# Middle-layer steps and scale rows moved behind a tile's weighted sums, in a four-layer attention kernel on one core

## The chip, the cores and the metric

One core of a Trainium2 chip runs the whole program. Its engines are TensorE (PE, with its weight loads as PEld), VectorE (DVE), ScalarE (ACT), GpSimd (POOL) and SyncE (SP), each with an instruction stream of its own; they meet in semaphores. The metric is the device time of one execution in microseconds, as the median of several runs.

## The reference, cut to what matters

The input is four images of 64 x 64 pixels with 128 channels. Four layers follow each other.

- Layer 0: two 3 x 3 convolutions, a gate, and causal attention over the 4096 pixels of each image.
- Layers 1 and 3 are the same attention over positions. Cut down:

```
q = x regrouped to (channels, positions)           # per image
energy[i, j] = sum_c q[c, i] q[c, j] / (|q_i| |q_j|)
attn = softmax(energy)                             # over j
out[c, i] = gamma * sum_j q[c, j] attn[i, j] + x
```

- Layer 2, the middle layer, works on rows of pixels:

```
left  = x @ (W_left + W_eq) + b;  gate = sigmoid(x @ W_gate + b)
right = sum over a row of (x @ W_right + b)
out   = layer_norm((left * right * gate) @ W_out + b_out + x)
```

## The kernel before

All matrix products are done in three parts (high x high, high x low, low x high), so every operand of TensorE has a high and a low half; the copy on ScalarE makes the high one, a subtraction on VectorE or POOL the low one.

Layer 0 runs first. Layers 1 to 3 run in one loop over 256 tiles n. LAYERS lists eight passes y = 0 to 7: an attention layer (1 or 3) for one image each. A pass has PER = 32 tiles, called slots t = 0 to 31 here: two halves of positions i (`ih`), and in each KT = 16 blocks j of 128 positions. In tile n TensorE does

1. `energy(n)`: scores of block j against 1024 positions, into a pair of PSUM banks. Where the block's mirror image has been kept, 4 or 8 transposes take the place of 6 or 12 matmuls; all eight slots from 16 to 23 are mirrored in full;
2. what `turn_first(n)` names, if anything;
3. `apply(n-2)`: the weighted sums of tile n-2, 12 matmuls into four accumulator banks (4 to 7);
4. what `turn_last(n)` names, if anything.

ScalarE does for tile n the exponentials (L929, L932, L933), then the turn of the first kind, then the copy `Ph` (L939, which waits until `apply(n-2)` has released the buffer), then the turn of the last kind. VectorE does the turn of the first kind, the subtraction `Pl` (L1357, behind `Ph`), then the turn of the last kind. In slots 1 and 17 both also empty the four accumulators (`evacuate`, L947 and L1170) ahead of `Ph` and `Pl`. `apply(n)` needs `Ph` and `Pl` of n.

The turns, by kind: "qt" transposes the next pass's positions (L668; copies on ScalarE, subtractions L1111 on VectorE), "rd" spreads their inverse norms (L453 on `rd`), "z" spreads the rows of scales gamma/sum (L453 on `gz`): VectorE multiplies the emptied accumulators `stash` by them (L1152, four times), VectorE (L1156) and POOL (L1474) add them into the image. `gz` is made by `scale_factors` at the end of slot 23 or the start of slot 0. Four of the passes (y = 1, 2, 5, 6) also host the middle layer of the image of the pass before: "ra" and "rb" the row sums (L686 on `xpart`, which VectorE reduces in L1163), "pt" a transpose (L698; high and low half `th`, `tl` L1220), "lg" left and gate (six matmuls; `ug` L1177 and L1181 on VectorE), and "oo" the outputs: transposes of the last group's output (L712) and the product of this group's (three matmuls); ScalarE moves that to `ot_sb` (L975), VectorE adds it to the image (L1187) and does the layer norm (L1190, L1196, L1201), POOL ends it.

Two PSUM pairs (banks 0-1 and 2-3) serve energies and turns alternately, in the order of the list ORDER. Each item takes the pair of the item two places earlier, and `pair_free` makes TensorE wait for whatever reads that one last: for "e" the exponentials, for "qt" the subtractions L1111, for "z" the four multiplications, for "pt" `tl`, for "lg" `ug`, for "oo" the copy to `ot_sb` and the addition L1187. In slots 2 and 3 ORDER reads e, z, e, qt: the positions take the pair of the scales. In slots 22 to 25 of a hosting pass it reads e, oo, lg, e, qt, pt, e, z, lg, e, oo.

Of the kernel before, what the change touches and what calls it, by code (L numbers as in the profile page):

```python
# [31 lines left out]
KT = NPOS // P  # L32
# [78 lines left out]
NL = len(LAYERS)  # L111
PER = 2 * KT
NT = NL * PER
# [8 lines left out]
def hosted(y):  # L122

    return batch(y - 1) if 1 <= y < NL and LAYERS[y - 1][0] == 1 else None
# [19 lines left out]
L2_START = [6, 8, 11, 13, 16, 18, 21, 23]  # L144
OUT_STEP = [10, 12, 15, 17, 20, 22, 25, 27, 30]


def turn_first(n):

    y, t = divmod(n, PER)  # L150
    if y < NL:
        if y >= 1 and t in (0, 3):
            return ("qt", y, 2 + t // 3)
        if y >= 1 and t == 5:
            return ("rd", y, 1)
        if t == 24:
            return ("z", y, 0)
        if y + 1 < NL and t in (23, 26):
            return ("qt", y + 1, (t - 23) // 3)
        if y + 1 < NL and t == 28:  # L160
            return ("rd", y + 1, 0)
        if hosted(y) is not None:
            if t == 4:
                return ("ra", hosted(y), 0)
            if t == 6:
                return ("rb", hosted(y), 0)
            if t in OUT_STEP:
                return ("oo", hosted(y), OUT_STEP.index(t))
    if t == 2 and y >= 1:
        return ("z", y - 1, 1)  # L170
    return None


def turn_last(n):

    y, t = divmod(n, PER)
    if y < NL and hosted(y) is not None:
        if t in L2_START:
            return ("pt", hosted(y), L2_START.index(t))
        if t - 1 in L2_START:  # L180
            return ("lg", hosted(y), L2_START.index(t - 1))
    return None


def pair_slots():

    order = []
    for n in range(NT + 3):
        order += [item for item in (("e", 0, n) if n < NT else None, turn_first(n), turn_last(n)) if item]
    return order  # L190


# [5 lines left out]
def build_program(nc, x, W1, b1, W2, b2, Wq, bq, Wk, bk, Wv, bv, W3, b3, gamma1,  # L198
# [3 lines left out]
    with ctx:  # L202
# [238 lines left out]
        def _(pe):  # L441
# [277 lines left out]
            def turn(item):  # L719
                kind, y, i = item  # L720
                pair = pair_free(item)
                if kind == "qt":
                    positions(y, 2 * i, pair)
                    positions(y, 2 * i + 1, pair + 1)
                elif kind == "rd":
                    inverse_norms(y, i, pair)
                elif kind == "z":
                    scales(y, i, pair)
                elif kind == "ra":
                    row_sums(y, pair)  # L730
                elif kind == "rb":
                    right_sums(y, pair)
                elif kind == "pt":
                    pair_transposed(y, i, pair)
                elif kind == "lg":
                    left_and_gate(y, i, pair)
                elif kind == "oo":
                    outputs(y, i, pair)
# [111 lines left out]
            for n in range(NT + 3):  # L850
                if n < NT:
                    energy(n)
                if n == 0:
                    attend(NG - 1, lc(NG - 1))
                if n == 1:
                    attention_out(NG - 1)
                if turn_first(n):
                    turn(turn_first(n))
                if n == 2:
                    pe.wait_ge(S["o_ready"], NG)  # L860
                if 2 <= n < NT + 2:
                    apply(n - 2)
                if turn_last(n):
                    turn(turn_last(n))


        @block.scalar
        def _(act):
# [80 lines left out]
            def turn(item):  # L949
                kind, y, i = item  # L950
                pair = PAIR[item]
                g = GROUPS * y + i
                if kind == "qt":
                    positions_high(y, 2 * i, pair)
                    positions_high(y, 2 * i + 1, pair + 1)
                elif kind == "rd":
                    normalised_high(y, i)
                elif kind == "rb":
                    act.wait_ge(S["rs_mm"], y + 1)
                    if y >= 1:  # L960
                        act.wait_ge(S["u_ready"], GROUPS * y)
                    for r in range(R):
                        a(rs2[:, :, r], psum[:, pair, 0:H], ACT.Identity, scale=0.5, bias=bias[:, BR:BR + 1]).then_inc(S["rs_ready"], 1)
                elif kind == "pt":
                    act.wait_ge(S["p_mm"], g + 1)
                    act.wait_ge(S["gt_mm"], g)
                    a(TH[:], psum[:, pair, :], ACT.Copy).then_inc(S["th2_ready"], 1)
                elif kind == "lg":
                    act.wait_ge(S["gt_mm"], g + 1)
                    act.wait_ge(S["g_ready"], g)  # L970
                    a(sg[:], psum[:, pair + 1, :], ACT.Tanh, scale=0.5, bias=bias[:, BG:BG + 1]).then_inc(S["sg_ready"], 1)
                elif kind == "oo" and i < GROUPS:
                    act.wait_ge(S["o_mm"], g + 1)
                    act.wait_ge(S["ot_mm"], g)
                    a(oT[:], psum[:, pair, :], ACT.Identity, bias=bias[:, BO:BO + 1]).then_inc(S["ot_ready"], 1)  # L975

            def gated_high(b, f):
                g = GROUPS * b + f
                act.wait_ge(S["g_ready"], g + 1)
                act.wait_ge(S["o_mm"], g)  # L980
                a(Gh[:], ug[:], ACT.Copy).then_inc(S["gh_ready"], 1)
# [57 lines left out]
            for n in range(NT + 3):  # L1039
                if n < NT:  # L1040
                    exponential(n)
                if n == 0:
                    attention_high(NG - 1)
                if turn_first(n):
                    turn(turn_first(n))
                if n % KT == 1 and n > 1:
                    evacuate(n // KT - 1)
                if n < NT:
                    exponential_high(n)
                if turn_last(n):  # L1050
                    turn(turn_last(n))
                kind, b, f = turn_last(n - 1) or (None, 0, 0)
                if kind == "lg":
                    gated_high(b, f)


        @block.vector
        def _(dve):
# [288 lines left out]
            for n in range(NT + 3):  # L1347
                y, t = divmod(n, PER)
                if t == 0 and y >= 1:
                    scale_factors(y - 1, 1)  # L1350
                if turn_first(n):
                    turn(turn_first(n))
                if n % KT == 1 and n > 1:
                    evacuate(n // KT - 1)
                if n < NT:
                    dve.wait_ge(S["ph_ready"], n + 1)
                    tt(Pl[:, n % 2], pexp[:, n % 2], Ph[:, n % 2].bitcast(F32), ALU.subtract).then_inc(S["pl_ready"], 1)  # L1357
                if n == 0:
                    pixels_out(NG - 1)
                if turn_last(n):  # L1360
                    turn(turn_last(n))
                if t == 23 and y < NL:
                    scale_factors(y, 0)
                if t == 26 and y < NL and LAYERS[y][0] == 1:
                    sum_rows(y, 0)
                if t == 2 and y < NL and hosted(y) is not None:
                    sum_rows(y - 1, 1)
# [3 lines left out]
        def _(gp):  # L1371
# [79 lines left out]
            def normalised_low(y, i):  # L1451

                for q in (2 * i, 2 * i + 1):
                    gp.wait_ge(S["xnh_ready"], 8 * y + 2 * q + 1)
                    xs = slice(q * CHUNK, (q + 1) * CHUNK)
                    tt(XNL[:, 0, xs], xn[:, 2 * q % 4], XNH[:, 0, xs].bitcast(F32), ALU.subtract).then_inc(S["xnl_pool"], 1)
# [42 lines left out]
            for n in range(NT + 3):  # L1499
                y, t = divmod(n, PER)  # L1500
                if n < NT:
                    keep_tiles(n)
                kind, k, i = turn_first(n) or (None, 0, 0)
                if kind == "rd":
                    normalised_low(k, i)
                elif kind == "z":
                    add_rows(k, i)
                kind, k, i = turn_first(n - 1) or (None, 0, 0)
                if kind == "qt" and i % 2 == 1:
                    inverse_norm(k, i // 2)  # L1510
                elif kind == "oo" and i >= 1:
                    scale_norm(k, i - 1)
                kind, k, i = turn_last(n - 1) or (None, 0, 0)
                if kind == "lg":
                    gated_low(k, i)


POOL_IDENT = 2
# [41 lines left out]
```

## Time and profile before

| | |
|---|---|
| median of 3 runs | 2706.69 us (2704.45 to 2707.81) |
| the profiled execution | 2698.28 us; span from first to last instruction 2696.6 us |
| mean granted TensorE clock | 0.988 |
| TensorE busy | 2597.8 us, 96% |
| VectorE busy | 1356.1 us, 50% |
| ScalarE busy | 1231.9 us, 46% |
| GpSimd busy | 551.4 us, 20% |

Busy time is the union of an engine's instructions. Matmuls are pipelined: the next one starts before the last has ended, so the start of an instruction and the start of the next one tell more than its length. A row of the timeline gives start, duration, engine, line, operation, output and inputs, and in brackets how long the engine had been idle and what ended that.

### The profile page before, as it was taken

Reading aid. Unit: us, or ns where it says so; the run is one execution under the profiler, and the core shown is the slowest. Engines: PE = TensorE matmul, PEld = TensorE weight load, DVE = VectorE, ACT = ScalarE, POOL = GpSimd, SP = SyncE. Lnnn points to the kernel's source line nnn. Section 1 sums busy time; section 2 is a strip of 40 time slices with the busy share of each in tenths; the row PEclk is TensorE's granted clock in tenths of the full one; section 3 lists DMA queues with packets and bytes.
Section 4 is the critical chain, followed back from the end, with each engine's and each line's share of the span. In section 5 each row is a group of like instructions: output and inputs, shape, how many; then the busy total and the mean of one; then the engine's idle time right before and its main releaser. Section 6 shows DMA issues by size and latency. Waiting matters only on the chain. (4 is left out here: it accounts for less than half of the span.)

```text
span 2696.6 us, 34169 instructions
## 1 busy us (share of the span) xinstructions
PE 2597.8 (96%) x13224; PEld 1874.6 (70%) x13224; DVE 1356.1 (50%) x2147; ACT 1231.9 (46%) x2022; POOL 551.4 (20%) x567
## 2 busy tenths in 40 slices
PE   8999999999999999879999999999999999999998
PEld 7765556655665566435888778788888887887886
DVE  3355625563455524555255565563443646746623
ACT  3234443344234432354455555554555545545543
POOL 3110011100111010001112442442111224434311
PEclk9999999999999999978999999999999999999999
DMA  3000000000000000300000000001010000000001
GB/s 94 20 24 20 16 24 24 24 13 24 24 24 20 8 17 16 79 4 13 1 1 1 1 1 1 1 17 47 16 48 1 1 1 1 1 1 17 17 1 32
DMA packets 91006, 46.74 MB, mean 17 GB/s; under 512 B 5088, under 2 KB 90848, under 8 KB 90848
## 3 DMA queue, kind: packets, MB, share of 16 engines
q1 hardware_dynamic: 90848, 44.56, 6.0%
q8 instruction: 108, 1.77, 0.3%
q14 instruction: 50, 0.41, 0.0%
HBM read 27.78 MB, written 16.78 MB: 17 GB/s over the span
## 5 line engine op out<-in xcount | busy, mean ns | idle before, releaser
L1357 DVE TENSOR_TENSOR pg<-pexp,pg 128x1024 fp32r<-128x1024 f32 x256 | 322.2, 1258 | 580.1 <-ACT pg L939 580.1
L1105 DVE TENSOR_REDUCE mpart<-psum 128x2 f32<-128x1024 f32 (+1 forms) x288 | 335.7, 1166 | 372.1 <-PE psum L553 296.0
L899 ACT ACTIVATE prob<-psum 128x1024 f32<-128x1024 f32 (+1 forms) x288 | 282.3, 983 | 436.5 <-PE psum L585 304.9
L939 ACT ACTIVATE pg<-pexp 128x1024 fp32r<-128x1024 f32 x256 | 271.5, 1060 | 369.2 <-PE psum L448 367.5
L446 PE MATMUL psum<-pg,t_planes 128*128 128x512 f32 x1024 | 414.5, 405 | 2.4 <-DVE stash L1170 2.4
L447 PE MATMUL psum<-pg,t_planes 128*128 128x512 f32 x1024 | 404.7, 395 | 0.0
L448 PE MATMUL psum<-pg,t_planes 128*128 128x512 f32 x1024 | 404.4, 395 | 0.0
L929 ACT ACTIVATE pexp<-psum 128x1024 f32<-128x1024 f32 x192 | 196.3, 1022 | 202.1 <-PE psum L448 200.7
L1468 POOL COPY kept<-pexp 128x512 f32<-128x512 f32 x192 | 114.5, 616 | 740.8 <-ACT pexp L929 740.8
L446 PE MATMUL psum<-planes,w2h 128*128 128x512 f32 x576 | 261.3, 454 | 0.0
L446 PE MATMUL psum<-xn_planes 128*128 128x512 f32 x640 | 257.7, 403 | 0.0
L448 PE MATMUL psum<-xn_planes 128*128 128x512 f32 x640 | 250.8, 392 | 0.0
L447 PE MATMUL psum<-xn_planes 128*128 128x512 f32 x640 | 250.4, 391 | 0.0
L448 PE MATMUL psum<-planes,w2l 128*128 128x512 f32 x576 | 231.1, 401 | 0.0
L447 PE MATMUL psum<-planes,w2h 128*128 128x512 f32 x576 | 231.1, 401 | 0.0
L448 PEld LDWEIGHTS psum<-pg,t_planes 128*128 128x128 f32 x1024 | 192.3, 188 | 46.4
L446 PEld LDWEIGHTS psum<-pg,t_planes 128*128 128x128 f32 x1024 | 192.9, 188 | 43.7 <-issue 3.4
L447 PEld LDWEIGHTS psum<-pg,t_planes 128*128 128x128 f32 x1024 | 192.8, 188 | 40.6
L446 PEld LDWEIGHTS psum<-planes,w2h 128*128 128x128 f32 x576 | 108.7, 189 | 94.1 <-issue 80.6
L553 PE MATMUL psum<-kop,qop 32*128 32x512 f32 (+1 forms) x576 | 143.4, 494 | 29.2 <-DVE mpart L1105 19.9
L611 PE MATMUL psum<-prob,vaug 128*32 128x512 f32 (+1 forms) x1152 | 162.0, 614 | 0.0
L553 PEld LDWEIGHTS psum<-kop,qop 32*128 32x128 f32 x576 | 54.8, 186 | 142.3 <-issue 71.3
(223 smaller groups left out, 4210.5 us busy)
## 6 DMA issues: line engine op xcount, KB each, us to landing
xin<-in_x SPq DMA_DIRECT2D x32, 256.0 KB, 3.2
obuf<-in_x SPq DMA_DIRECT2D x32, 256.0 KB, 2.8
after_layer<-obuf SPq DMA_DIRECT2D x32, 256.0 KB, 2.2
xt_a<-after_layer SPq DMA_DIRECT2D x4, 1024.0 KB, 8.0
xt_b<-after_layer SPq DMA_DIRECT2D x4, 1024.0 KB, 10.2
out_x<-xt_a SPq DMA_DIRECT2D x16, 256.0 KB, 2.9
out_x<-xt_b SPq DMA_DIRECT2D x16, 256.0 KB, 2.9
prob<-in_L_conv_W SPq DMA_DIRECT2D x1, 1152.0 KB, 8.1
```

The costliest lines, as they stand in the source:

```text
L446: mm(o, wh, xh, start=start, stop=False)
L447: mm(o, wh, xl, start=False, stop=False)
L448: return mm(o, wl, xh, start=False, stop=stop)
L553: last = mm(psum[:, bank + a, 0:width], qop[rows_, g % 3, t * P:(t + 1) * P], kop[rows_, kslot(key), 0:width], start=True, stop=True)
L611: last = mm(psum[q * G32:(q + 1) * G32, bP, w0:], vaug[:, (key % VSLOTS) * TILES + q, :], prob[:, (e + q // 2) % 4, q % 2, w0:], start=n = ...
L899: a(prob[:, e % 4, :, w0:], psum[:, exp_bank(g, i):exp_bank(g, i) + 2, w0:], ACT.Exp).then_inc(S["exp_done"], 1)
L929: a(pexp[:, n % 2], psum[:, pair:pair + 2, :], ACT.Copy if mirrored[0] else ACT.Exp, accum_out=zsum[:, ih, j:j + 1]).then_inc(S["p_ready"], 1)
L939: a(Ph[:, n % 2], pexp[:, n % 2], ACT.Copy).then_inc(S["ph_ready"], 1)
L1105: red(mpart[:, 2 * tp:2 * tp + 2, kc], psum[:, bank:bank + 2, 0:width], AX.X, ALU.max).then_inc(S["s_drained"], 1)
L1357: tt(Pl[:, n % 2], pexp[:, n % 2], Ph[:, n % 2].bitcast(F32), ALU.subtract).then_inc(S["pl_ready"], 1)
L1468: nc.gpsimd.tensor_copy(store[KEPT[j // TILES, 2 * ih + q]][j % TILES], pexp[:, n % 2, q * CHUNK:(q + 1) * CHUNK]).then_inc(S["kept_done"], 1)
```

## The change

In each slot a list of turns takes the place of at most one. The scales ("z", slots 24 and 2) and those outputs ("oo") that fall in the second half of a pass (slots 17, 20, 22, 25, 27, 30) now stand in `turns_last`, behind `apply`, instead of between `energy` and `apply`. On ScalarE and VectorE the same lists are used, so there these turns now follow the tile's `Ph` and `Pl`. The outputs of slots 10, 12 and 15 stay where they were.

```diff
--- before.py
+++ after.py
@@ -145,48 +145,44 @@
 OUT_STEP = [10, 12, 15, 17, 20, 22, 25, 27, 30]
 
 
-def turn_first(n):
+def turns_first(n):
 
     y, t = divmod(n, PER)
-    if y < NL:
-        if y >= 1 and t in (0, 3):
-            return ("qt", y, 2 + t // 3)
-        if y >= 1 and t == 5:
-            return ("rd", y, 1)
-        if t == 24:
-            return ("z", y, 0)
-        if y + 1 < NL and t in (23, 26):
-            return ("qt", y + 1, (t - 23) // 3)
-        if y + 1 < NL and t == 28:
-            return ("rd", y + 1, 0)
-        if hosted(y) is not None:
-            if t == 4:
-                return ("ra", hosted(y), 0)
-            if t == 6:
-                return ("rb", hosted(y), 0)
-            if t in OUT_STEP:
-                return ("oo", hosted(y), OUT_STEP.index(t))
-    if t == 2 and y >= 1:
-        return ("z", y - 1, 1)
-    return None
-
-
-def turn_last(n):
+    items = []
+    if 1 <= y < NL:
+        items += [("qt", y, 2 + t // 3)] if t in (0, 3) else [("rd", y, 1)] if t == 5 else []
+    if y + 1 < NL:
+        items += [("qt", y + 1, (t - 23) // 3)] if t in (23, 26) else [("rd", y + 1, 0)] if t == 28 else []
+    if y < NL and hosted(y) is not None:
+        items += [("ra", hosted(y), 0)] if t == 4 else [("rb", hosted(y), 0)] if t == 6 else []
+        if t in OUT_STEP and t < KT:
+            items.append(("oo", hosted(y), OUT_STEP.index(t)))
+    return items
+
+
+def turns_last(n):
 
     y, t = divmod(n, PER)
+    items = []
+    if y >= 1 and t == 2:
+        items.append(("z", y - 1, 1))
+    if y < NL and t == 24:
+        items.append(("z", y, 0))
     if y < NL and hosted(y) is not None:
+        if t in OUT_STEP and t >= KT:
+            items.append(("oo", hosted(y), OUT_STEP.index(t)))
+        if t - 1 in L2_START:
+            items.append(("lg", hosted(y), L2_START.index(t - 1)))
         if t in L2_START:
-            return ("pt", hosted(y), L2_START.index(t))
-        if t - 1 in L2_START:
-            return ("lg", hosted(y), L2_START.index(t - 1))
-    return None
+            items.append(("pt", hosted(y), L2_START.index(t)))
+    return items
 
 
 def pair_slots():
 
     order = []
     for n in range(NT + 3):
-        order += [item for item in (("e", 0, n) if n < NT else None, turn_first(n), turn_last(n)) if item]
+        order += ([("e", 0, n)] if n < NT else []) + turns_first(n) + turns_last(n)
     return order
 
 
@@ -854,14 +850,14 @@
                     attend(NG - 1, lc(NG - 1))
                 if n == 1:
                     attention_out(NG - 1)
-                if turn_first(n):
-                    turn(turn_first(n))
+                for item in turns_first(n):
+                    turn(item)
                 if n == 2:
                     pe.wait_ge(S["o_ready"], NG)
                 if 2 <= n < NT + 2:
                     apply(n - 2)
-                if turn_last(n):
-                    turn(turn_last(n))
+                for item in turns_last(n):
+                    turn(item)
 
 
         @block.scalar
@@ -1041,17 +1037,17 @@
                     exponential(n)
                 if n == 0:
                     attention_high(NG - 1)
-                if turn_first(n):
-                    turn(turn_first(n))
+                for item in turns_first(n):
+                    turn(item)
                 if n % KT == 1 and n > 1:
                     evacuate(n // KT - 1)
                 if n < NT:
                     exponential_high(n)
-                if turn_last(n):
-                    turn(turn_last(n))
-                kind, b, f = turn_last(n - 1) or (None, 0, 0)
-                if kind == "lg":
-                    gated_high(b, f)
+                for item in turns_last(n):
+                    turn(item)
+                for kind, b, f in turns_last(n - 1):
+                    if kind == "lg":
+                        gated_high(b, f)
 
 
         @block.vector
@@ -1348,8 +1344,8 @@
                 y, t = divmod(n, PER)
                 if t == 0 and y >= 1:
                     scale_factors(y - 1, 1)
-                if turn_first(n):
-                    turn(turn_first(n))
+                for item in turns_first(n):
+                    turn(item)
                 if n % KT == 1 and n > 1:
                     evacuate(n // KT - 1)
                 if n < NT:
@@ -1357,8 +1353,8 @@
                     tt(Pl[:, n % 2], pexp[:, n % 2], Ph[:, n % 2].bitcast(F32), ALU.subtract).then_inc(S["pl_ready"], 1)
                 if n == 0:
                     pixels_out(NG - 1)
-                if turn_last(n):
-                    turn(turn_last(n))
+                for item in turns_last(n):
+                    turn(item)
                 if t == 23 and y < NL:
                     scale_factors(y, 0)
                 if t == 26 and y < NL and LAYERS[y][0] == 1:
@@ -1500,19 +1496,18 @@
                 y, t = divmod(n, PER)
                 if n < NT:
                     keep_tiles(n)
-                kind, k, i = turn_first(n) or (None, 0, 0)
-                if kind == "rd":
-                    normalised_low(k, i)
-                elif kind == "z":
-                    add_rows(k, i)
-                kind, k, i = turn_first(n - 1) or (None, 0, 0)
-                if kind == "qt" and i % 2 == 1:
-                    inverse_norm(k, i // 2)
-                elif kind == "oo" and i >= 1:
-                    scale_norm(k, i - 1)
-                kind, k, i = turn_last(n - 1) or (None, 0, 0)
-                if kind == "lg":
-                    gated_low(k, i)
+                for kind, k, i in turns_first(n) + turns_last(n):
+                    if kind == "rd":
+                        normalised_low(k, i)
+                    elif kind == "z":
+                        add_rows(k, i)
+                for kind, k, i in turns_first(n - 1) + turns_last(n - 1):
+                    if kind == "qt" and i % 2 == 1:
+                        inverse_norm(k, i // 2)
+                    elif kind == "oo" and i >= 1:
+                        scale_norm(k, i - 1)
+                    elif kind == "lg":
+                        gated_low(k, i)
 
 
 POOL_IDENT = 2
```

## Rows read from the trace of the kernel before

**Rows 1.** Waits of TensorE from 1245 us on: total us, times, longest.

```profile
PE psum L712 <- DVE tl L1220: 14.1, 8, 1.8
PE psum L453 <- DVE gz L1142: 7.3, 8, 1.2
PE psum L668 <- DVE ug L1177: 3.4, 4, 0.9
PE psum L712 <- DVE ug L1177: 3.4, 4, 0.9
```

**Rows 2.** Windows; after each engine's busy us (instructions) come PEclk, DMA share, GB/s.

```profile
1138.30:1141.70 3.40, 3.40 (x14) 1.52 (x7) 1.16 (x6) 0.60 (x1) 0.00 (x0) 0.51 0.00 0
1500.00:1600.00 100.00, 93.55 (x479) 76.96 (x479) 68.69 (x139) 55.88 (x102) 48.63 (x44) 1.00 0.00 1
```

**Rows 3.** Timeline of TensorE, pass 1, slots 2 to 4.

```profile
1425.45 1.04 PE L453 MATMUL psum<-ident,gz 128*128 128x128 f32 x8
1426.24 0.48 PE L446 MATMUL psum<-pg,t_planes 128*128 128x512 f32 x1
...
1429.12 0.40 PE L446 MATMUL psum<-xn_planes 128*128 128x512 f32 x1
...
1431.86 1.11 PE L668 MATMUL psum<-ident,xt_b 128*128 128x128 f32 x8
...
1437.42 1.00 PE L686 MATMUL psum<-rowpair,xpart 128*128 128x64 f32 x8
```

**Rows 4.** Timeline of VectorE and ScalarE in the same stretch.

```profile
1426.18 2.48 DVE L1152 TENSOR_TENSOR stash<-stash,psum 128x512 f32<-128x512 f32 x4
1428.58 2.40 DVE L1156 TENSOR_TENSOR xt_a<-stash,xt_a 128x512 f32<-128x512 f32 x2
1429.38 1.06 ACT L939 ACTIVATE pg<-pexp 128x1024 fp32r<-128x1024 f32 x1 [2.62 <-PE psum L448]
1430.91 1.21 DVE L1357 TENSOR_TENSOR pg<-pexp,pg 128x1024 fp32r<-128x1024 f32 x1
1432.04 3.90 DVE L1163 TENSOR_REDUCE xpart<-xt_a 128x128 f32<-128x1024 f32 x2
1435.87 1.27 DVE L1111 TENSOR_TENSOR t_planes<-psum,t_planes 128x512 fp32r<-128x512 f32 x2
```

**Rows 5.** Timeline of TensorE, pass 1 (hosting), slots 17 to 25.

```profile
1515.06 1.04 PE L754 MATMUL psum<-ident,kept 128*128 128x128 f32 x8
1517.86 0.66 PE L712 MATMUL psum<-ident,ot_sb 128*128 128x128 f32 x4 [1.76 <-DVE tl L1220]
...
1519.06 0.40 PE L446 MATMUL psum<-pg,t_planes 128*128 128x512 f32 x1
...
1521.85 0.40 PE L446 MATMUL psum<-th,sqh 128*128 128x512 f32 x1
...
1523.26 1.04 PE L754 MATMUL psum<-ident,kept 128*128 128x128 f32 x8
...
1552.50 1.22 PE L668 MATMUL psum<-ident,xt_a 128*128 128x128 f32 x8 [0.86 <-DVE ug L1177]
...
1560.94 1.06 PE L453 MATMUL psum<-ident,gz 128*128 128x128 f32 x8 [1.22 <-DVE gz L1142]
...
1566.03 0.39 PE L446 MATMUL psum<-xn_planes 128*128 128x512 f32 x1
```

**Rows 6.** Timeline of VectorE and ScalarE in that stretch.

```profile
1518.55 0.69 DVE L1187 TENSOR_TENSOR xt_a<-psum,xt_a 128x512 f32<-128x512 f32 x1 [0.75 <-PE psum L712]
...
1520.60 1.14 DVE L1201 SCALAR_TENSOR_TENSOR xt_a<-xt_a,mv,ln_s 128x128 f32<-128x128 f32 x4
...
1523.03 1.06 ACT L939 ACTIVATE pg<-pexp 128x1024 fp32r<-128x1024 f32 x1
1524.12 1.61 DVE L1357 TENSOR_TENSOR pg<-pexp,pg 128x1024 fp32r<-128x1024 f32 x1 [0.78 <-ACT pg L939]
...
1551.70 0.74 DVE L1177 SCALAR_TENSOR_TENSOR ug<-psum,bias,rs 128x512 f32<-128x512 f32 x1
```

## The prediction

> **What bounds the kernel now.** The page comes first: TensorE is busy 96% of the span, VectorE 50%, ScalarE 46%, and the chain that ended last lies wholly in the last 4 us, so it tells nothing of the middle. The attention stage (256 tiles, from about 1180 us on) has to be read from TensorE's own idle time. The list of waits from 1245 us on [rows 1] shows how little there is: VectorE's `tl` holds the output step L712 eight times (14.1 us), `gz` holds the scales L453 eight times (7.3), `ug` holds the positions L668 and the output step four times each (3.4 and 3.4). Nearly everything else TensorE does back to back, at full clock [rows 2]. So one microsecond more or less of waiting on TensorE is one microsecond of the whole; VectorE's and ScalarE's durations count only where TensorE waits for them. Timelines of two stretches [rows 3 to 6] then say what a step waits for, in the order in which each engine takes its work.
>
> **What the change moves.** Nothing is added or removed: same matmuls, same DMAs, and the list ORDER, by which score pairs of PSUM are dealt out, keeps its order, since in every slot the moved step already stood behind the energies and ahead of "lg". SP has no part in it, and POOL takes its steps in the same order. What changes is (a) TensorE runs a tile's weighted sums (`apply`) before the step and not behind it; (b) VectorE takes the tile's own subtraction `Pl` (L1357) before the step's work, and ScalarE its copy `Ph` (L939) before the step's copy. `Ph` of tile n waits for `apply`(n-2), the very sums that now stand ahead of the step. So the step's work on VectorE can only begin when these sums are over, copied and subtracted, while TensorE goes on and soon meets a step that wants the PSUM pair back; all that is queued on TensorE stands behind that step. This chain is the whole question.
>
> Its length, from the start S of the moved step on TensorE: `Ph` starts at S+0.26 (behind the sums, the next step started at 1429.12 and `Ph` at 1429.38) and takes 1.06; `Pl` follows in 0.03 (1524.09 to 1524.12) and takes 1.22 as a rule, 1.21 in this slot [rows 3, 4, 6]: VectorE is through at S+2.57. Its next instruction starts 0.08 before that, as rows 4 show between neighbours, and TensorE goes on 0.06 after a release (`ug` ends at 1552.44, the positions start at 1552.50 [rows 5, 6]).
>
> **Scales in slot 2, seven layers (y = 1 to 7).** Before: scales at 1425.45, their four multiplications at once (1426.18, 2.48 us), all done before the positions at 1431.86, which take the same pair two places later in ORDER [rows 3, 4]. After: sums first (2.79 without transposes ahead of them: 1519.06 to 1521.85 [rows 5]), so S = 1428.24; the multiplications end at S + 2.57 - 0.08 + 2.48, and the positions may start at S+5.03 = 1433.27. TensorE is there at 1431.86, since the exchange itself costs nothing. New wait: 1.41 in each layer.
>
> Behind it, in the four layers that host the middle layer (y = 1, 2, 5, 6), VectorE has the two additions (2.40), the row reductions L1163 (3.90) and the positions' subtractions L1111 (1.27) in a row [rows 4]; `Pl`, which stood among them, is over by then. The row-sum step L686 takes the pair of the positions and needs the last of these: 1433.21 + 2.32 + 3.82 + 1.20 + 0.06 = 1440.61 against 1437.42 before [rows 3], 3.19 late with the 1.41 included. Together 4 x 3.19 + 3 x 1.41 = **+17.0 us**. `Pl`'s price is the open part: 1.22 here, 1.61 once [rows 4, 6], so a wait of 1.4 to 1.8; I take the former.
>
> **Scales in slot 24.** The wait for `gz` goes: 1.22 in a hosting layer [rows 5], (7.3 - 4 x 1.22)/4 = 0.61 in the others [rows 1], each with 0.16 more, by which neighbouring matmuls overlap (twelve start within 2.79, so 0.23 apart, and each lasts 0.40 [rows 5]). In the other four layers the pair is wanted only by the energies two tiles on, some 6.3 us (0.79 + 2.74 + 2.79) behind S, against 5.03: nothing is late next, **4 x -0.77 = -3.1 us**. In a hosting layer "lg" follows the scales and the next tile's energies take their pair: TensorE is ready at S + 0.79 + 1.41 and waits until S+5.03. From the positions of slot 23 to these energies it was 13.53 (1552.50 to 1566.03 [rows 5]), 8.44 of it to the scales; it becomes (8.44 - 1.38) + 2.80 + 5.03 = 14.89: +1.36 in each.
>
> **Output steps in slots 17, 20, 22, 25, 27, 30 of hosting layers.** Slot 17: energies 1515.06, sums 0.79 later (eight transposes, as 1425.45 to 1426.24), output step at S = 1515.85 + 2.88 = 1518.73 with no wait for `tl`. But in this slot ScalarE first empties the accumulators: `Ph` starts 1.18 behind the step after the sums (1521.85, 1523.03 [rows 5, 6]). Then `Pl` and the layer norm's addition (0.69): S + 1.18 + 1.06 + 0.03 + 1.22 - 0.08 + 0.69 + 0.06 = 1522.89 is when the energies of slot 18, which take the outputs' pair, may start. They started at 1523.26 [rows 5]: -0.37. Slot 20: the wait of 0.86 on `ug` is covered by the sums now, and the pair's next user comes after another energies and sums: -1.02. Slots 22 and 23: the energies of 23 may start at S + 2.49 + 0.69 + 0.06 = S+3.24; the layer norm lasts 3.19 from its addition (1518.55 to 1521.74 [rows 6]) and the first step of "lg" (`ug`, 0.74) is queued behind it, so the positions of slot 23, which take lg's pair, start at S + 2.49 + 3.19 - 0.08 + 0.74 + 0.06 = S+6.40, with S = energies of 22 + 0.79 + 2.88: 10.07 in all. Before: 2.80 from energies to the late output step (as 1515.06 to 1517.86) and then 1.20 + 2.79 + 1.41 + 0.88 + 1.02 = 7.30 to the positions, 10.10. The two old waits come back as 0.6 and 2.3: -0.03. Slot 27: the inverse norms of slot 28 may start at S+3.24, and TensorE is there at S + 1.20 + 1.77 (energies half mirrored, an estimate by half of 0.79 and 2.74): +0.27. Slots 25 and 30 have full energies and sums between step and next user. With slot 24 a hosting layer gets -0.37 - 1.02 - 0.03 + 1.36 + 0.27 = +0.21, **+0.8 us** for four. The ends: -1.4 each, if the wait of slot 25's energies is hidden, +1.5 each with `Pl` at 1.61 throughout.
>
> **Sum.** 17.0 - 3.1 + 0.8 = +14.7 us on the profiled execution's 2698.28 (span 2696.6), 2713.0. The timed median, 2706.69, lies 8.4 above that execution; on it I expect 2721.4.
>
> **A rule against it.** The stretch 1500 to 1600 holds waits of 1.76 and keeps a granted clock of 1.00 (2.4 GHz); 3.4 us in the seam between the stages had 0.51 (1.2 GHz) [rows 2]. The Trainium skill, "TensorE: Matmul & The Clock Gate", section "Why this matters for your kernels", says that pauses between bursts of matmuls bring the clock back to its lower level. By that rule the longer waits to come would cost more than their length; the trace has shown no such fall in this stage so far.
>
> **Rivals.** *All waits go* (faster): VectorE is half idle, so the moved work fits and nothing inherits the waits. Then 14.1 + 7.3 + 3.4 + 3.4 + 24 x 0.16 = 32 us go: 2675. For it: [rows 1]. It decides if VectorE's chain is shorter than TensorE's way to the next user of the pair: in slot 2 5.03 would have to be under 3.62, and `Ph` and `Pl` alone are 2.3 of it. With the late slots alone free of heirs it is 17 - 32 = -15: 2692. Together 9%. *Waits only change places* (no change): slot 2's is smaller than I make it and balances slot 24's gain: 2707, 9%. Against it: the two engines take their instructions in the order written, and all durations are read there. *The clock falls* behind the new waits of slots 23 and 25 (2.3 and 2.7 us): if in each hosting layer 3.4 us run at 1.2 GHz, 1.7 us are lost each, 6.8 in all: 2728. 12%; against it stands 1.00 over the waits of today [rows 2].
>
> **How the numbers follow.** Forecast 70%, clock 12%, no change 9%, faster 9%. The forecast's own range: slot 2 between 1.3 and 1.8 (seven) and its sequel between 1.6 and 2.0 (four), hosting layers between -1.4 and +1.5: +6.8 to +23.5, 2713 to 2730. The range asked for reaches a little into the no-change and the clock case: 2710 to 2731. A difference under 0.2% (5.4 us) can't be told from none here. Faster 9%, same 9%, slower 82%.
>
> **What would show it.** In the list of waits after: no `tl`, no `gz`; instead L668 waiting seven times for `stash` L1152 (about 1.3), L686 four times for L1111 (about 1.7), energies waiting four times for L1152 (about 2.7) and eight times for the layer norm's addition L1187 (0.6 to 1.5), L668 four times for `ug` (about 2.2). Granted clock 1.00 from 1250 us on. The prediction is wrong if L668 shows no wait for `stash`, or if `Pl` of slot 2 stands behind the multiplications.

## The result and the profile after

The changed kernel is slower: 2731.16 us (median of 6 runs, 2723.80 to 2733.24) against 2704.86 (6 runs, 2703.51 to 2707.81) for the kernel before on the same chip, a ratio of 1.0097 [1.0085, 1.0108], 26.3 us. The direction and the waits were forecast; the size was not. 2721.4 is 9.8 too low, and the range ended at 2731. The six runs of the kernel after spread with the clock: 2723.80 came with a mean granted clock of 0.984, the three from 2732.59 to 2733.24 with 0.980.

| | before | after |
|---|---|---|
| profiled execution, span | 2698.28, 2696.6 us | 2728.52, 2726.6 us |
| mean granted TensorE clock | 0.988 | 0.981 |
| TensorE busy | 2597.8 us | 2614.7 us |
| VectorE, ScalarE, GpSimd busy | 1356.1, 1231.9, 551.4 us | 1370.5, 1232.6, 551.8 us |

TensorE does the same 13224 matmuls and is busy 16.9 us longer with them: only part of the 30.0 us by which the span grew is waiting. Line numbers after are 4 lower than before (L668 is L664 now).

Waits of TensorE from 1250 us on (total us, times, longest), the kernel after, the same view as [rows 1]:

```profile
PE psum L442 <- DVE stash L1148: 10.3, 4, 2.6
PE psum L664 <- DVE stash L1148: 8.5, 7, 1.2
PE psum L750 <- issue: 8.3, 8, 1.5
PE psum L664 <- DVE ug L1173: 8.2, 4, 2.0
PE psum L682 <- DVE t_planes L1107: 6.3, 4, 1.6
```

`tl` and `gz` are gone, and every wait that the prediction listed is there, in its number of times and nearly its length (energies behind the scales 2.6 for 2.7, positions 1.2 for 1.3, row sums 1.6 for 1.7, `ug` 2.0 for 2.2). The mirrored energies L750, waiting for the layer norm's addition, are put down to "issue". These five lines sum to 41.6 us, the four of [rows 1] to 28.2: 13.4 more, where the span grew by 30.0.

TensorE in slots 2 to 4 of pass 1, after, the same view as [rows 3]:

```profile
1431.07 1.03 PE L449 MATMUL psum<-ident,gz 128*128 128x128 f32 x8
1431.86 0.47 PE L442 MATMUL psum<-xn_planes 128*128 128x512 f32 x1
...
1436.08 1.22 PE L664 MATMUL psum<-ident,xt_b 128*128 128x128 f32 x8 [1.22 <-DVE stash L1148]
1437.06 0.48 PE L442 MATMUL psum<-pg,t_planes 128*128 128x512 f32 x1
...
1443.51 1.10 PE L682 MATMUL psum<-rowpair,xpart 128*128 128x64 f32 x8 [1.58 <-DVE t_planes L1107]
1444.42 0.48 PE L442 MATMUL psum<-pg,t_planes 128*128 128x512 f32 x1
```

VectorE there, after, the same view as [rows 4]:

```profile
1432.41 1.23 DVE L1353 TENSOR_TENSOR pg<-pexp,pg 128x1024 fp32r<-128x1024 f32 x1 [3.40 <-ACT pg L935]
1433.56 2.47 DVE L1148 TENSOR_TENSOR stash<-stash,psum 128x512 f32<-128x512 f32 x4
...
1438.36 3.90 DVE L1159 TENSOR_REDUCE xpart<-xt_a 128x128 f32<-128x1024 f32 x2
1442.17 1.28 DVE L1107 TENSOR_TENSOR t_planes<-psum,t_planes 128x512 fp32r<-128x512 f32 x2
```

`Pl` stands ahead of the multiplications now and idles 3.40 for `Ph`. From the scales to the positions it takes 1436.08 - 1431.07 = 5.01; the prediction had 5.03. Then the unexpected part: windows (PE, PEld, DVE, ACT, POOL busy, PEclk, DMA share, GB/s), after, the same view as [rows 2]:

```profile
1250.00:1445.00 195.00, 191.50 (x937) 153.50 (x938) 84.87 (x96) 100.21 (x184) 31.82 (x38) 1.00 0.01 2
1445.40:1448.80 3.40, 3.40 (x9) 2.53 (x8) 0.00 (x0) 0.00 (x0) 0.00 (x0) 0.50 0.00 0
1530.00:1558.00 28.00, 25.52 (x142) 21.22 (x142) 20.01 (x51) 16.42 (x25) 12.89 (x12) 1.00 0.00 1
1558.00:1564.90 6.90, 6.12 (x19) 5.14 (x20) 3.50 (x5) 2.54 (x10) 3.13 (x3) 0.51 0.01 2
1564.90:1600.00 35.10, 32.32 (x160) 26.30 (x159) 24.82 (x46) 17.06 (x33) 12.84 (x13) 1.00 0.00 0
1759.40:1766.30 6.90, 6.08 (x19) 5.11 (x20) 3.54 (x5) 2.55 (x10) 3.18 (x3) 0.51 0.00 0
2291.90:2295.30 3.40, 3.40 (x11) 2.72 (x11) 1.87 (x3) 2.44 (x10) 1.61 (x1) 0.50 0.02 5
2480.00:2506.90 26.90, 21.69 (x115) 17.52 (x114) 18.49 (x41) 13.58 (x26) 13.32 (x12) 1.00 0.00 1
2507.00:2510.40 3.40, 3.40 (x9) 2.65 (x8) 2.48 (x4) 0.00 (x0) 0.00 (x0) 0.51 0.45 126
```

In five stretches, 24.0 us in all, the granted clock is about 0.5 (1.2 GHz): one behind the row sums of pass 1, and one in the late slots of each of the four hosting passes (in pass 6 only behind the wait of slot 25, from 2507.0 on). Before, the clock was full through the whole stage:

```profile
1240.80:2690.00 1449.20, 1414.32 (x6916) 1157.42 (x6912) 736.48 (x1142) 763.96 (x1411) 417.69 (x428) 1.00 0.03 9
```

TensorE in slots 22 to 25 of pass 1, after, the same view as [rows 5], has one of the falls inside:

```profile
1555.67 1.06 PE L750 MATMUL psum<-ident,kept 128*128 128x128 f32 x8 [0.58 <-issue]
1558.78 1.98 PE L664 MATMUL psum<-ident,xt_a 128*128 128x128 f32 x8 [2.04 <-DVE ug L1173]
1560.42 0.77 PE L442 MATMUL psum<-pg,t_planes 128*128 128x512 f32 x1
...
1565.32 0.60 PE L694 MATMUL psum<-ident,xt_a 128*128 128x128 f32 x4
1565.67 0.47 PE L442 MATMUL psum<-xn_planes 128*128 128x512 f32 x1
...
1576.33 0.50 PE L442 MATMUL psum<-xn_planes 128*128 128x512 f32 x1 [2.59 <-DVE stash L1148]
```

The fall begins in the wait of 2.04 and outlasts it: the weighted sums behind the positions take 4.90 (1560.42 to 1565.32); before, the same sums took 2.87 (from 1553.48 to 1556.35, at full clock).

Pass 6 shows what the same slots take where the clock falls later. The energies of slots 23 and 24, before in pass 1:

```profile
1550.60 1.03 PE L754 MATMUL psum<-ident,kept 128*128 128x128 f32 x8
1556.71 0.48 PE L446 MATMUL psum<-xn_planes 128*128 128x512 f32 x1
```

and after in pass 6:

```profile
2488.21 1.06 PE L750 MATMUL psum<-ident,kept 128*128 128x128 f32 x8 [0.58 <-issue]
2495.52 0.48 PE L442 MATMUL psum<-xn_planes 128*128 128x512 f32 x1
```

From the one to the other it was 6.11 before; after, it is 7.31 at full clock (pass 6) and 10.00 with the fall (pass 1, 1555.67 to 1565.67). The longer wait makes 1.20 of the growth and the fall 2.69.

**The account of the profiled executions.** Of the 30.0 us of span, 3.6 arose before the first sums of the attention stage (they start at 1264.21 before, 1267.78 after), in the seam between the stages, which the change does not touch (in the traces of the experiments these sums start anywhere from 1264.36 to 1272.21); I do not count them. The remaining 26.5 are as much as the medians differ. By differences of start times between the same two points of both traces:

| term | predicted | measured |
|---|---|---|
| slot 2: seven layers, and the row sums of four | +17.0 | +18.0 (7 x 1.51 and 4 x 1.85) |
| slot 24, four other layers | -3.1 | -3.0 |
| late slots of four hosting layers, clock full | +0.8 | +1.4 (0.36 each) |
| falls of the clock | 0 | +10.0 (1.54 behind row sums; 2.66, 2.62, 1.53, 1.60 in late slots) |

The 0.36 is put together from slots at full clock: -0.08 from slot 16 to slot 25 in pass 6, ahead of its fall, and +0.44 from there to slot 31 in the passes whose fall comes earlier. The last row is what each hosting layer took beyond that. That the waits bring the falls has to be tested apart.

### The profile page after: what moved, and what is told of

The parts are those of the page before. It is cut to its first block and busy times, and to the rows that moved or that the text cites. A ratio compares the mean times of both kernels' runs of the same rounds, so it can differ in the third digit from the quotient of the medians.

```text
span 2726.6 us, 34169 instructions
## 1 busy us (share of the span) xinstructions
PE 2614.7 (96%) x13224; PEld 1884.5 (69%) x13224; DVE 1370.5 (50%) x2147; ACT 1232.6 (45%) x2022; POOL 551.8 (20%) x567
```

## Experiments

All on the kernel after, unless said; line numbers shift with each edit. In the first four and the next four the kernel before measured 2703.23 (21 runs) and 2703.04 (13), in the last 2703.68 (7).

**1. The scales of slot 2 put back.** My theory: two causes, waits that VectorE's order makes, and falls of the clock behind them. Rival: TensorE's new order is to blame as such.

```diff
 def turns_first(n):
+    if y >= 1 and t == 2: items.append(("z", y - 1, 1))
 def turns_last(n):
-    if y >= 1 and t == 2: items.append(("z", y - 1, 1))
```

> The changed kernel with one part undone: the scales of slot 2 stand between energies and sums again. Theory 'VectorE's queue plus clock': the seven waits of the positions (1.5 us each) and the four of the row sums (1.85) go, 18 us, and with them the one fall of the clock behind pass 1's row sums (about 1.5): near 2712, 7 over the kernel before. Rival 'order on TensorE' (the cost is that TensorE itself runs the mixed order of transposes and matmuls more slowly, spread over all moved steps): 7 of the 23 moved kinds of step go back, so less than 8 us come back, 2723 or more.

Measured 2710.38, ratio 1.0026 [1.0017, 1.0036]. Of the 26.3 us, 7.2 are left: slot 2 alone carries some 19. In the profile the attention stage is at +4.65, which is on the low side, as this execution was the fastest of the ten (2703.46, mean clock 0.986; the others 0.981 to 0.984). The clock still falls once in each hosting pass, as in this window of its trace (columns as above):

```profile
1552.00:1555.40 3.40, 3.40 (x10) 2.63 (x9) 1.56 (x3) 2.13 (x10) 1.32 (x1) 0.50 0.00 0
```

**2. One wait filled with work.** The matmuls of "lg" in slot 22 are done three times, only the last ones signalled, so that TensorE works where it waited for `ug`.

```diff
-                three(psum[:, pair, :], sqh[:, L_, :], ...).then_inc(S["lr_mm"], 1)
+                for _ in range(3 if g == 6 else 1):
+                    last = three(psum[:, pair, :], sqh[:, L_, :], ...)
+                last.then_inc(S["lr_mm"], 1)
```

(The gate's three the same way.)

> The changed kernel; in slot 22 of the hosting passes the six matmuls of lg are done three times over (same values, same banks; only the last signals), which fills most of TensorE's wait ahead of slot 23's positions with matmuls (2.8 us more work per pass). Theory 'clock': the waits end when VectorE is done, so the added work is free, and TensorE keeps 2.4 GHz through slots 22 to 24: the 2 to 2.3 us that each hosting pass loses there beyond the waits come back, 2731 - 9 = 2722, with no stretch at 0.5 in slots 22 to 24. Rival 'the loss there is not the clock's': 2731. Rival 'TensorE's work counts in full': 4 x 2.8 more, 2742.

Measured 2731.49, ratio 1.0108 [1.0092, 1.0123]: a miss. The wait for `ug` is gone and slot 23 has full clock, but the next long wait of the pass is left, and in its trace the fall stands behind that one in all four hosting passes. The attention stage of that trace, the fastest of the four runs, is 3.2 shorter than that of the kernel after (+23.4 for +26.5); the medians show no gain. Two windows of pass 1 and that wait:

```profile
1554.00:1558.00 4.00, 3.97 (x26) 3.33 (x25) 3.90 (x13) 1.79 (x4) 2.68 (x4) 1.00 0.00 0
1571.50:1574.90 3.40, 2.93 (x7) 2.35 (x8) 3.37 (x5) 0.00 (x0) 1.24 (x1) 0.50 0.00 0
```

```profile
PE psum L442 <- DVE stash L1152: 10.4, 4, 2.6
```

**3. VectorE's order alone.** TensorE, ScalarE and POOL as after; VectorE takes the scales' and outputs' work before `Pl`.

```diff
+                for item in turns_last(n):
+                    if item[0] in ('z', 'oo'): turn(item)
                 if n < NT:
                     dve.wait_ge(S["ph_ready"], n + 1)
                     tt(Pl[:, n % 2], ...)
                 for item in turns_last(n):
-                    turn(item)
+                    if item[0] not in ('z', 'oo'): turn(item)
```

> TensorE, ScalarE and POOL as in the changed kernel; VectorE alone takes a moved step (scales, outputs) ahead of the tile's Pl again. Theory 'VectorE's queue': slot 2 has no wait for the multiplications, but the row sums still wait about 2.5 in four passes (+10); slot 24 -0.4 in hosting passes and -0.75 in the others; slots 17 and 20 lose their old waits (-1.9, -1.0), slots 22 and 23 -0.6: +10 - 3 - 16 = -9 against before, about 2696, up to 2700 if the clock still falls in slot 23. Rival 'order on TensorE': no change from the changed kernel, 2731.

Measured 2704.62, ratio 1.0006 [0.9997, 1.0015]. TensorE's order is that of the kernel after, and 25 of the 26 us are gone: the rival falls, VectorE's new order is the cause, with `Pl` ahead of the moved work. ScalarE keeps its new order here, so that is not it either. That the kernel is no faster than before, against my 2696 to 2700, lies for the most part in the clock: its trace has four stretches at half clock, two of them behind the row sums, where I expected none, and they cost about 1.5 apiece. The two waits that are left (row sums and `ug`) were reckoned with, the first at 10; all moved steps together save 6.7 in the trace, not 9. The waits and one such window:

```profile
PE psum L682 <- DVE t_planes L1107: 9.7, 4, 2.4
PE psum L664 <- DVE ug L1173: 8.4, 4, 2.1
```

```profile
1644.30:1647.70 3.40, 3.40 (x10) 2.65 (x9) 0.00 (x0) 0.00 (x0) 0.00 (x0) 0.51 0.00 0
```

**4. Both, and "lg" ahead of `Pl` too.** Experiment 1's edit, and experiment 3's with `'lg'` added to the kinds taken early.

> Scales of slot 2 in front again; on VectorE the moved steps and lg stand ahead of Pl. Theory 'VectorE's queue': per hosting pass slot 17 -1.9, slot 20 -1.0, slots 22 and 23 -1.8, slot 24 -0.4, other passes -0.75: -20.6 - 3.1 = -24 against before, 2681, faster than both kernels, full clock from 1250 us on. Rival 'order on TensorE': no better than the first experiment, 2711 or more. Rival 'late Pl holds the sums': L446 waits for pg at slots 19 and 24, and part of the 24 is lost: 2685 to 2700.

Measured 2689.28, ratio 0.9948 [0.9935, 0.9960], faster than before, though not the 2681 of my theory. The clock is full from 1250 us to the end of the stage, but `Pl` (the wait for `pg`) is late once in each hosting pass, as the rival had it:

```profile
PE psum L442 <- DVE pg L1356: 3.9, 4, 1.0
PE psum L664 <- DVE ug L1173: 3.9, 4, 1.0
```

**5. Both long waits filled.** As experiment 2 with `g >= 6`: "lg" of slots 22 and 24.

> As the second experiment, but lg of slot 24 is repeated three times too, so the wait of slot 25's energies is filled with matmuls as well. Theory 'clock': the fall that moved behind that wait in the second experiment is gone in all four passes (1.5 us each) and none comes elsewhere in slots 22 to 26: 6 to 9 under the changed kernel, 2722 to 2725. Rival 'the late slots lose in another way': 2731 as the changed kernel, with or without stretches at 0.5.

Measured 2720.47, ratio 1.0063 [1.0049, 1.0076], as expected. No late slot of any hosting pass has half clock now; one stretch behind the row sums of pass 2 is left:

```profile
1250.00:1640.00 390.00, 382.00 (x1867) 310.77 (x1866) 203.71 (x301) 203.59 (x379) 108.61 (x112) 1.00 0.01 1
1640.20:1643.60 3.40, 3.40 (x9) 2.62 (x8) 0.15 (x1) 0.00 (x0) 0.00 (x0) 0.50 0.00 0
1643.70:2700.00 1056.30, 1040.18 (x5051) 853.41 (x5050) 537.16 (x820) 553.57 (x1024) 307.35 (x314) 1.00 0.04 12
```

The kernel does 96 matmuls more (12 in each of eight steps), some 22 us at 0.23 from one start to the next, and is faster for it by 8.9: 17.4 over the kernel before on its chip, where the kernel after is 26.3 over it on its own (the intervals of the two ratios do not meet). In the profiles' attention stages it is 7.7 (+18.8 against +26.5). The late slots of a hosting layer are +0.57 here, 0.21 more than the waits alone made them at full clock: the repeats overrun the waits a little. What is gained comes from the clock.

**6. Scales of slot 2 alone moved.** The kernel before with this one step behind the sums; as a diff on the kernel after:

```diff
 def turns_first(n):
+    if y < NL and t == 24: items.append(("z", y, 0))
...
-        if t in OUT_STEP and t < KT:
+        if t in OUT_STEP:
 def turns_last(n):
-    if y < NL and t == 24: items.append(("z", y, 0))
...
-        if t in OUT_STEP and t >= KT: ...
```

> The kernel before with one part of the change alone: the scales of slot 2 behind the sums. Theory 'waits': 7 x 1.5 + 4 x 1.85 = +18, and now and then 1.5 for a fall of the clock behind the row sums, near 2722. Rival 'the parts help each other' (the slot-2 cost comes only with the other moved steps): under 2713.

Measured 2723.03, ratio 1.0074 [1.0058, 1.0089]: 20.0 us, of which the profile gives +21.1 to the attention stage, with two falls behind row sums. Its new waits are the two that the kernel after has in slots 3 and 4:

```profile
PE psum L662 <- DVE stash L1146: 8.5, 7, 1.2
PE psum L680 <- DVE t_planes L1105: 6.2, 4, 1.6
```

**7. Scales of slot 24 alone moved.** As experiment 6, with `t == 24` left in `turns_last` and slot 2's scales put back in `turns_first`.

> The kernel before with the scales of slot 24 alone behind the sums. Theory 'waits' by its own sum: 4 x -0.75 in the other passes, 4 x +1.3 in the hosting ones: +2, 2706; if the clock falls behind the wait of slot 25's energies (2.6 us) in each hosting pass, as it did in the second experiment, 4 x 1.5 more: +8, 2712. Rival 'the fall needs slot 23's wait': no stretch at 0.5 and +2. Rival 'scales in slot 24 gain' (gz's wait goes and nothing follows): -8.

Measured 2711.02, ratio 1.0029 [1.0019, 1.0039], +7.5 in the profile's attention stage. The rival that this part gains falls, and so does the one that a fall of the clock needs slot 23's long wait: that wait is 0.9 here, as before, and three of the four hosting passes still show a fall. Passes with a fall lose 2.90, 3.05 and 3.08, the one without 1.47. The wait and one window:

```profile
PE psum L440 <- DVE stash L1146: 10.4, 4, 2.6
```

```profile
1768.10:1771.50 3.40, 3.19 (x8) 2.51 (x9) 3.37 (x5) 0.00 (x0) 0.99 (x1) 0.51 0.12 35
```

**8. The best version.** Experiment 4 with "lg" ahead of `Pl` in slot 22 only.

```diff
-                    if item[0] in ('z', 'oo', 'lg'):
+                    if item[0] in ("z", "oo") or item[0] == "lg" and t == 22:
```

> As the fourth experiment, but on VectorE lg goes ahead of Pl in slot 22 alone. Theory 'late Pl': the wait of 1.0 us of slot 19's sums for Pl goes in four passes, and nothing follows: 4 under the fourth experiment, 2685. Rival: lg's ug is now late for the transposes of slot 18 (L694 waits about 1 us) and nothing is gained, 2689.

Measured 2684.75, ratio 0.9932 [0.9920, 0.9945]: 18.3 us under the kernel before. The wait for `pg` is gone, no wait is longer than 1.0, and the clock is full:

```profile
1250.00:2670.00 1420.00, 1407.96 (x6875) 1153.90 (x6874) 748.62 (x1129) 760.51 (x1407) 417.02 (x426) 1.00 0.03 9
```

**9. The filling without the waits.** Experiment 5's edit on the kernel before, to see what 96 matmuls cost where those waits don't exist.

> A control: the kernel before with the repeated lg matmuls of the fifth experiment (12 more in slot 22 and 12 in slot 24 of the four hosting passes, 2.8 us each). If these cost nothing only where TensorE waits anyway, they count here nearly in full: 4 x 5.6 less the 1.0 us of slot 23's old wait that they cover, +18 to +22, about 2723. If repeating matmuls is free or helps in itself, 2703 or less, and the fifth experiment says nothing of the clock.

Measured 2721.36, ratio 1.0064 [1.0047, 1.0081]: they cost 17.7 us there, which is their 22 less the 4.5 of old waits (3.4 for `ug`, 1.1 for `gz`) that they cover. The same matmuls take 8.9 away from the kernel after, so what they displace in it (two waits and what came behind them) was worth more than they are.

## Why the prediction was wrong

**The step that failed** is the sum's: it carried every late start at full clock, on the sentence "the trace has shown no such fall in this stage so far", and held the falls apart as a rival of 12% (6.8 us, 2728). They came, in every hosting layer and at one row-sum step, and cost 10.0 in the profiled execution. Experiment 5 shows that they hang on the waits: with the two long ones of the late slots filled by matmuls the clock is full in these slots; experiment 2, with one of the two filled, has the fall behind the other; in experiment 7 one trace holds passes with and without, 1.5 apart. [Rows 2] could not carry that sentence: it was true of the whole stage, but the waits under its full clock were 1.76 at the longest [rows 5], and the change was to bring 2.3 and 2.7. The Trainium skill, "TensorE: Matmul & The Clock Gate", section "Why this matters for your kernels", warns that idle gaps between bursts of matmuls bring the lower clock. The traces agree in kind (0.50 behind a wait of 2.04), but the gaps that the section warns of are longer than any wait here. The rival of the falling clock landed 3 us under the measured time.

**Slot 2** held: chain 5.01 for 5.03, `Pl` 1.23 for 1.22, the positions' wait and the row sums' where they were put. The term is 1.0 short. What I left out is how slowly TensorE starts again: behind a wait the sums begin 1437.06 - 1436.08 = 0.98 after the positions, not 0.86, and 0.91 after the row sums, not 0.81. The trace of before had it already, behind a wait of 0.86 that starts the positions at 1552.50 [rows 5]:

```profile
1553.48 0.48 PE L446 MATMUL psum<-pg,t_planes 128*128 128x512 f32 x1
```

**Slot 24** held where no middle layer is hosted: -0.75 each for -0.77. In hosting layers alone it is +1.47 without a fall (experiment 7) for +1.36.

**Output steps.** Over the late slots of a hosting layer, slot 24 with them, it is +0.36 for +0.21 at full clock, so this part of the sum held too. In slots 22 and 23 the old waits of 1.76 and 0.86 come back as 0.58 and 2.05, which makes -0.04 for -0.03. Of the miss of 9.8 the waits thus make some 1.7 and the clock 10.0; against them, the kernel before came out 1.8 lower over all six runs than the 2706.69 that I built on.

**The rivals.** That all waits go needed 5.03 under 3.62, and 5.01 came. That waits only change places in slot 2 fell with experiment 6. What neither of them named is in experiments 3, 4 and 8: the loss sits in part (b) of the change, VectorE's order. With `Pl` behind the moved work, TensorE's new order costs nothing measurable on balance (the old waits that go pay for the row sums' and for four falls of the clock); with slot 2's scales left in front and one "lg" taken early as well, the kernel gains 18.

**Open.** Why a wait of a given length brings the lower clock in one pass and not in another: in experiment 7 the four waits of 2.6 are alike, and three falls followed. Length alone does not decide it: the row sums' wait of 1.58 had a fall behind it in pass 1, where waits of 1.76 in the kernel before never had one.

## What to carry to other kernels

When a step is moved on the bottleneck engine, look at what its helpers must now do first: here one subtraction of 1.2 us, which has to wait 3.40 for its input, was moved ahead of the helper's real work and cost 25 us. Price a new wait on TensorE by its length, by a restart of some 0.1, and by the granted clock behind it; a trace without long waits says nothing about what long ones do. Move on one engine at a time: TensorE's order and VectorE's order need not be the same list.

## What the runs showed of the hardware

- A wait can cost more than itself: one of 2.04 was followed by sums that took 4.90 for 2.87, with the granted clock at 0.50 to 0.53 (1.2 GHz) for 6.9 us, 0.7 of them still inside the wait. Three of the five such stretches of that trace lasted 3.4. A fall cost 1.5 to 2.7 there.
- Repeated matmuls whose results are overwritten, put in the place of such waits, made the program 8.9 us faster; in the kernel before, which has only short waits there, they cost 17.7.
- TensorE lost some 0.1 on its first step behind a wait (0.98 for 0.86 from positions to sums), at full clock.
